# A graph attention layer: the first 80 gathers fetch raw x rows, K, V and Q are made in one pass, and results are stored inside the loop

### Which function is being tuned?

```python
h = jnp.maximum(_layernorm(x, axis=-1), 0.0)
Qh = (h @ WQ + bQ).reshape(n, H, D)      # K and V likewise
Eh = (edge_attr @ WE + bE).reshape(-1, H, D)
score = Kh[src] * Qh[dst] * inv_sqrt_d * Eh
score = jnp.exp(jnp.clip(score.sum(-1, keepdims=True), -5.0, 5.0))
msg = Vh[src] * score
wV = jax.ops.segment_sum(msg, dst, num_segments=n)
return x + wV.reshape(n, H * D)
```

### What was edited?

Source indices of the first 10,240 edges (10 blocks) are loaded first of all, and GpSimd's first 80 gathers fetch raw rows of x (256 bytes) by them, ahead of any table. These edge rows then go through the node pass as ten further chunks (10 to 19, of 128 x 8 rows): they are normalised, projected to K and V, and copied into slots 0 to 9. The pass makes K, V and Q of a node chunk together; its matmuls contract over 64 rows, with one half of the partitions for each of the two blocks of a pair, where those of before contract over 128 rows with zero blocks in the weights. VectorE now scales the normalised rows, which GpSimd did. The index work is spread over the chunks. The loop has 16 slots, twelve of them in the space of the accumulator, and is unrolled 16 times. TensorE now sums messages into a window of 64 nodes per partition half, a product with a small shift matrix carries what the next window shares, VectorE adds x, and the sync engine stores each window in the loop, in order, four blocks behind; x windows are loaded again for this. The accumulator's zeroing and the final transposes go.

```diff
+EARLY = 10
+EARLY_LOADS = [(0, 1), (1, 3), (3, EARLY)]
...
-UNROLL = 4
-EARLY = UNROLL - 1
+UNROLL = 16
+HOT = 4
 NITER = NSUPER // UNROLL
+STORE_LAG = 4
...
+            load_early_idx(0)
+            load_x_rows(0)
+            load_early_idx(1)
+            load_x_rows(1)
+            load_x_rows(2)
+            load_early_idx(2)
+            load_x_rows(3)
+            sp.wait_ge(weights_loaded, 16 * 6)
+            load_x_rows(4)
...
+            for c in range(NCHUNK):
+                s = c % 2
+                sp.wait_ge(rows_copied, FIRST_PAIR[c + 1])
+                for a, b in CUTS:
+                    sp.dma_start(kv_v[a:b, c * CT:(c + 1) * CT, :], kvq_out[a:b, s, :, 0:2 * F]).then_inc(kv_stored[s], 16)
+                for a, b in CUTS:
+                    sp.dma_start(q_v[a:b, c * CT:(c + 1) * CT, :], kvq_out[a:b, s, :, 2 * F:]).then_inc(q_stored[s], 16)
...
+            def store_window(sup, s, half, base, first):
+
+                if half == 0:
+                    sp.wait_ge(win_added, sup + 1)
+                    sp.sem_inc(store_begun, 1)
+                if not (first and half == 0):
+                    sp.wait_ge(win_stored[1 - half], 16 * (sup + half))
+                sp.dma_start(out[bass.ds(base, WINDOW), :], out_win[s][half * WINDOW:(half + 1) * WINDOW, :]).then_inc(win_stored[half], 16)
+
+            def loads(sup, first_edge, k, store, first=False):
+                s = k % 2
+                if store:
+                    done = window_bases(sup - STORE_LAG)
+                    store_window(sup - STORE_LAG, s, 0, done[0], first)
+                base = window_bases(sup)
                 sp.wait_ge(attrT_done, sup - 1)
-                load_attr(first_edge, k % 2)
+                load_attr(first_edge, s)
                 sp.wait_ge(qe_done, sup - 1)
-                load_q(base, k % 2)
-
-            sp.wait_ge(base_loaded, 32)
-            first_bases = [sp.value_load(base_i[0:1, g:g + 1], min_val=0, max_val=N - 1) for g in range(2 * HALVES)]
-            sp.wait_ge(pad_stored, 16)
+                load_q(base, s)
+                if store:
+                    store_window(sup - STORE_LAG, s, 1, done[1], first)
+                sp.wait_ge(win_added, sup - 1)
+                load_x(base, s)
...
-            def scale(c, s, slot_used):
-                pool.wait_ge(rstd_done, c + 1)
-                if slot_used:
-                    pool.wait_ge(hT_done, c - 1)
-                nc.gpsimd.tensor_tensor(
-                    h_sb[s].rearrange("p (t f) -> p t f", f=F), centred[:, bass.ds(c * CF, CF)].rearrange("p (t f) -> p t f", f=F),
-                    rstd[:, bass.ds(c * CT, CT)][:, :, None].to_broadcast([NP, CT, F]), ALU.mult).then_inc(h_done, 1)
...
+            for n, (j, end) in enumerate(EARLY_LOADS):
+                pool.wait_ge(early_idx_loaded[n], 16)
+                for early in range(j, end):
+                    for t in range(TILES):
+                        g, half = t // HALVES, t % HALVES
+                        pool.indirect_dma_start(x_edge[early][:, t * F:(t + 1) * F], None, x,
+                                                bass.IndirectOffsetOnAxis(early_idx[:, early * HALVES + half, g:g + 1], 0)).then_inc(x_gathered[early], 16)
...
             for s in range(2):
                 pool.wait_ge(kv_stored[s], 32 * (NCHUNK // 2))
-            for k in range(UNROLL):
+            for k in range(EARLY, UNROLL):
+                if SLOT_AT[k] < RW:
+                    pool.wait_ge(src_cast, 1)
+                elif SLOT_AT[k] < 2 * RW:
+                    pool.wait_ge(rel_made, GQ)
                 gather(k, k, False)
             with pool.If(any_outside(pool) < 1):
-                pool.wait_ge(h_again, NCHUNK)
-                for k in range(EARLY):
-                    gather(UNROLL + k, UNROLL + k, False)
-                for k in range(EARLY, UNROLL):
-                    gather(UNROLL + k, k, True)
-                with pool.Fori(2, NITER) as i:
+                with pool.Fori(1, NITER) as i:
                     for k in range(UNROLL):
                         gather(UNROLL * i + k, k, True)
...
+            def keep_edges(j):
+                if j in SLOT_AT and 2 * RW <= SLOT_AT[j] < 4 * RW:
+                    act.wait_ge(idx_turned, GQ if SLOT_AT[j] < 3 * RW else 2 * GQ)
+                for a in range(EPAIRS):
+                    pair = FIRST_PAIR[NCHUNK + j] + a
+                    act.wait_ge(rows_done, pair + 1)
+                    nc.scalar.copy(kv[j][:, 2 * a:2 * a + 2, :],
+                                   node_ps[pair % NODE_BUFS][:, :, 0:2 * F]).then_inc(rows_copied, 1)
...
+            def carry_on(sup):
+                for half in range(HALVES):
+                    act.wait_ge(win_summed, HALVES * sup + half + 1)
+                    rows = slice(half * WINDOW, (half + 1) * WINDOW)
+                    nc.scalar.copy(carry[rows, :], win_ps[rows, :]).then_inc(carried, 1)
...
+            def add_x(sup, s, loads, stored):
+
+                dve.wait_ge(win_summed, HALVES * (sup + 1))
+                dve.wait_ge(carried, HALVES * (sup + 1))
+                dve.wait_ge(x_win_loaded[s], 32 * loads)
+                if stored:
+                    dve.wait_ge(win_stored[1], 16 * (sup - 1))
+                nc.vector.tensor_tensor(out_win[s][:], win_ps, x_win[s][:], ALU.add).then_inc(win_added, 1)
...
+            def project_h(c):
+                pe.wait_ge(hT_copied, c + 1)
+                rows, width = rows_at(c)
+                cols = slice(0, 3 * F) if c < NCHUNK else slice(0, 2 * F)
+                n_cols = cols.stop
+                for a in range(width // (2 * F)):
+                    pair = FIRST_PAIR[c] + a
+                    if pair >= NODE_BUFS:
+                        pe.wait_ge(rows_copied, pair - NODE_BUFS + 1)
+                    for blk in range(2):
+                        nc.tensor.matmul(node_ps[pair % NODE_BUFS][0:rows, blk, 0:n_cols], ones3[:, 0:rows], b3[:, cols], start=True, stop=False)
+                    for blk in range(2):
+                        half = slice(blk * F, (blk + 1) * F)
+                        last = nc.tensor.matmul(node_ps[pair % NODE_BUFS][0:rows, blk, 0:n_cols], hT_sb[half, c % 2, a, 0:rows], w_node[half, blk, cols],
+                                                start=False, stop=True)
+                    last.then_inc(rows_done, 1)
...
+            FIRST_TURN = 6
+            for c in range(NALL + 1):
+                if c < NALL:
+                    turn_h(c)
+                if c == 1:
+                    pe.wait_ge(weights_loaded, 16 * 6)
+                    pe.wait_ge(bias_split, 1)
+                turn = c - FIRST_TURN
+                if 0 <= turn < 2 * GQ:
+                    turn_index(turn)
+                if c >= 1:
+                    project_h(c - 1)
+                if turn == 2 * GQ + 2:
+                    count_outside()
+            pe.wait_ge(rows_copied, NCOPIES)
...
-                sum_by_node(msg[k % 2], onehot[k], True)
+                    pe.wait_ge(win_added, sup)
+                    pe.wait_ge(carried, HALVES * sup)
+                    pe.wait_ge(shift_built, HALVES * sup + 1)
+                else:
+                    pe.wait_ge(shift_built, 1)
+                for g in range(G):
+                    last = nc.tensor.matmul(win_ps[lower, :], onehot[k % HOT][:, g, 0, :], msg[k % 2][:, g, 0, :], start=g == 0, stop=first and g == G - 1)
+                if not first:
+                    last = nc.tensor.matmul(win_ps[lower, :], shift[upper, :], carry[upper, :], start=False, stop=True)
+                last.then_inc(win_summed, 1)
+                for g in range(G):
+                    if g == G - 1:
+                        pe.wait_ge(carried, HALVES * sup + 1)
+                    nc.tensor.matmul(win_ps[upper, :], onehot[k % HOT][:, g, 1, :], msg[k % 2][:, g, 1, :], start=g == 0, stop=False)
+                nc.tensor.matmul(win_ps[upper, :], shift[lower, :], carry[lower, :], start=False, stop=True).then_inc(win_summed, 1)
```

More of the change, by code:

```diff
@@ L68 @@
 NWINDOW = -(-N // WINDOW)
-UNROLL = 4
-EARLY = UNROLL - 1
+UNROLL = 16
+HOT = 4
 NITER = NSUPER // UNROLL
+STORE_LAG = 4
 assert GP * GQ == NGROUP and NITER * UNROLL == NSUPER and OVERLAP % G == 0
 assert NP * NPP == N and NCHUNK * CT == NPP and NCHUNK % 2 == 0
-assert NCHUNK // 2 - 1 == GQ
+NALL = NCHUNK + EARLY
+EPAIRS = TILES // 2
+NODE_BUFS = 2
+FIRST_PAIR = [PAIRS * c for c in range(NCHUNK)] + [PAIRS * NCHUNK + EPAIRS * j for j in range(EARLY + 1)]
+NCOPIES = FIRST_PAIR[-1]
+assert EARLY < UNROLL and CUTS[-1][1] == NP
 def build(nc, x, src, dst, edge_attr, WQ, bQ, WK, bK, WE, bE, WV, bV, out):
     kv_table = nc.dram_tensor("kv_table", (N, 2 * F), FP32).ap()
-    q_table = nc.dram_tensor("q_table", (N + WINDOW, F), FP32).ap()
+    q_table = nc.dram_tensor("q_table", (N, F), FP32).ap()
     ctx = ExitStack()
@@ L110, in build @@
         x_sb = sb("x_sb", [NP, NPP * F])
[L111 to L121, removed]
```

(204 more changed lines are left out.)

506 lines of the change are left out of this document (219 added, 287 removed).

### What did one profiled run look like?

How to read it: one execution, slowest core, us unless ns; L and a number is a source line. 1 busy time by engine, 2 the same in 40 slices (tenths; PEclk the granted TensorE clock), 3 DMA queues, 4 the chain that set the end, 5 groups by cost and what they waited for, 6 DMA issues and landing times.

```text
span 2245.7 us, 33130 instructions
## 1 busy us (share of the span) xinstructions
PE 1485.5 (66%) x9062; PEld 1233.3 (55%) x9062; DVE 928.8 (41%) x1972; ACT 346.4 (15%) x771; POOL 1612.9 (72%) x1705
## 2 busy tenths in 40 slices
PE   7998666566666666666665665766666666666656
PEld 3566555455555555555554555655555555555546
DVE  5316444434444344443434434343443444444343
ACT  3422111111111111111111111111111111111110
POOL 4347777777777777777777777777777777777772
PEclk9859777787768777778778778777776776876885
DMA  5324233333323233333333323333233333332332
GB/s 136 99 80 110 80 84 82 80 83 80 84 79 84 79 84 84 78 84 80 82 84 79 84 78 84 84 79 83 79 83 79 84 83 78 84 84 79 83 80 78
DMA packets 149755, 188.56 MB, mean 84 GB/s; under 512 B 64925, under 2 KB 118410, under 8 KB 149616
## 3 DMA queue, kind: packets, MB, share of 16 engines
q0 software_dynamic: 53472, 109.27, 18.9%
q1 hardware_dynamic: 96245, 79.12, 12.4%
q10 hardware_dynamic: 24, 0.00, 0.0%
HBM read 175.43 MB, written 12.82 MB: 84 GB/s over the span
## 4 chain that ended last, share of the span: by engine, by line
POOL 47%; issue 19%; DVE 13%; DMA 10%; PE 8%; ACT 1%; DVEq 1%; POOLq 1%; SPq 0%; ACTq 0%
POOL kv L365 47%; DMA kv<-kv_table,idx_slot 10%; PE bank L804 3%; DVE prod L683 3%; DVE msg L692 3%; DVE logits L687 3%; DVE prod L675 2%; PE bank L803 1%; PE wide L952 1%; ACT wide L505 1%; DVE clipped L689 1%; PE wide L793 1%; PE wide L804 1%; DVE idx_slot L626 1%; DVEq L626 0%
## 5 line engine op out<-in xcount | busy, mean ns | idle before, releaser
L365 POOL DMA_INDIRECT kv<-kv_table,idx_slot x1640 | 1561.5, 952 | 520.3 <-issue 472.3
L882 PE MATMUL wide<-onehot,msg 128*64 128x64 f32 x3328 | 345.6, 283 | 716.9 <-DVE acc L708 710.6
L882 PEld LDWEIGHTS wide<-onehot,msg 128*64 128x64 f32 x3328 | 309.5, 191 | 761.8 <-DVE acc L708 754.0
L626 DVE COPY idx_slot<-src_idx 128x8 uint32 (+1 forms) x212 | 41.1, 196 | 833.8 <-DMA kv<-kv_table,idx_slot 833.7
L872 PE MATMUL bank<-w_edge,attrT 128*128 128x128 f32 x1664 | 317.8, 350 | 0.0
L872 PEld LDWEIGHTS bank<-w_edge,attrT 128*128 128x128 f32 x1664 | 271.8, 248 | 69.0 <-issue 69.0
L495 ACT COPY attrT<-wide 128x512 f32<-128x512 f32 x208 | 121.7, 585 | 1035.3 <-PE wide L864 1035.3
L909 PE MATMUL bank<-q_win,onehotT 128*128 128x128 f32 x1664 | 268.6, 315 | 1.8 <-DMA q_win<-q_table 1.8
L909 PEld LDWEIGHTS bank<-q_win,onehotT 128*128 128x128 f32 x1664 | 252.1, 231 | 2.1 <-issue 2.1
L864 PE MATMUL wide<-ident,attr 128*128 128x128 f32 x832 | 211.2, 403 | 1.7 <-issue 1.7
L897 PE MATMUL wide<-ident,onehot 128*128 128x128 f32 x832 | 190.1, 374 | 0.0
(11 more groups left out here) (90 smaller groups left out, 551.7 us busy)
## 6 DMA issues: line engine op xcount, KB each, us to landing
attr<-in_edge_attr SPq DMA_DIRECT2D x208, 256.0 KB
kv<-kv_table,idx_slot POOLq DMA_INDIRECT x1640
q_win<-q_table SPq DMA_DIRECT2D x416, 16.0 KB
kv_table<-kv_out SPq DMA_DIRECT2D x10, 560.0 KB
q_table<-q_out SPq DMA_DIRECT2D x10, 280.0 KB
out<-x_sb SPq DMA_DIRECT2D x5, 448.0 KB
x_sb<-in_x SPq DMA_DIRECT2D x3, 560.0 KB
x_sb<-in_x SPq DMA_DIRECT2D x1, 1120.0 KB
```

Source lines behind the costliest of these rows:

```text
L365: pool.indirect_dma_start(kv[k][:, t, :], None, kv_table, bass.IndirectOffsetOnAxis(idx_slot[k][:, t:t + 1], 0)).then_inc(kv_gathered[k], 16)
L882: last = nc.tensor.matmul(sum_ps[0:F, block * WINDOW:(block + 1) * WINDOW], messages[:, g, half, :], hot[:, g, half, :], start=g == 0 and ...
```

### What were the times without the change?

| what | value |
|---|---|
| time, median of 3 runs (lowest to highest) | 2236.04 us (2226.84 to 2248.43) |
| the profiled execution: its time, its span | 2247.54 us, 2245.7 us |
| busy over the span: GpSimd, TensorE, VectorE, ScalarE | 72%, 66%, 41%, 15% |
| chain that ended last: GpSimd, issue, VectorE, DMA, TensorE | 47%, 19%, 13%, 10%, 8% |
| mean busy share of the DMA engines, 0 to 20 us and in the loop | 0.73, 0.31 |
| one chunk of the K and V pass (TensorE from 59.98 to 68.75 us) | 8.8 us |
| one chunk of the Q pass, about 99 to 149 us | 6.1 us |
| granted TensorE clock: 0 to 80 us, 80 to 100, 100 to 160, in the loop | 1.00, 0.85, 0.50, 0.75 to 0.76 |
| first blocks of the loop: sums by node start | 173.95, 179.00, 184.24 us |
| last gather starts, span ends | 2209.96, 2245.7 us |

### What was expected?

The prediction took GpSimd's 1,664 gathers to bound the kernel: 5 us start + 2,090 us gathers + 14 us idle + 13 us tail = 2,122 us, range 2,100 to 2,168 us.

### What happened to the run time?

Run time went down by 5.7%.

The changed kernel takes 2107.53 us (median of 4, 2106.80 to 2108.02); the kernel before takes 2232.43 us (median of 4, 2226.84 to 2248.43). The ratio is 0.9426 (0.9386 to 0.9467). The forecast was 2,122 us. The profiled execution took 2107.94 us, over a span of 2106.1 us.

What follows compares the result with a forecast made beforehand.

Steps and rivals of the forecast that it cites:

- a start at 5 us: GpSimd's first gather: moves to about 5 us, when a first load has landed.
- 2,090 us of gathers: GpSimd over the whole kernel: all 1,664 gathers stay, 208 blocks taking 2,090 us.
- 14 us of idle: GpSimd between gathers: 6 us until the tables are stored, 8 us more for block 0's messages.
- 13 us of tail: After the last gather: its landing, 6 us of scores and sums, some 4 us of store.
- the pace of the gathers: GpSimd in the loop: a gather starts every 1.25 us, so a block takes 10.05 us.
- The side-by-side products: Node pass on TensorE: 64-row products in two partition halves may run side by side, 8 to 9 us a chunk.
- the lack of overlap: Node pass, halves not overlapping: about 13 us a chunk, tables near 140 us, idle about 55 us, time 2,165 us.
- The falling clock: Node pass on TensorE: the last chunks are slower as the clock falls, within 8 to 9 us a chunk.
- The edge chunks: Between node pass and loop: ten chunks, some 6 us each, let the loop begin near 170 us.
- Block 16: GpSimd's gathers at block 16: wait for block 0's messages, 8 us more idle.
- The pace of the loop: The loop: its pace stays, since sums, carry and stores fit in 10 us a block.
- the strongest way to the other side: Unrolled loop falls behind the gathers: 10.8 us a block, not 10.05; 2,270 us. Slower by over 1%: chance 0.02.

### Why was the prediction right?

**The main cause.** GpSimd's 1,664 gathers, 1.25 us each, bound both kernels, so what counts is when they start, what stops them and what follows. The change starts them at 2.9 us instead of 94 (75 in another execution of the kernel before), because the first 80 need no table. With these 80 taken out and all the rest of the change kept, GpSimd first waited until 113.8 us, and the kernel took 2206.2 us (one execution) instead of 2107.5: the raw gathers are worth 99 us of the gain of 125. The other 26 us, against the median of the kernel before (its executions run from 2,227 to 2,262 us), come from the rest of the change, although it stores the tables later. Against the one profiled execution of the kernel before, whose span is 41 us longer than without raw gathers, these are 26 us of idle, 21 us of tail and 14 us of pace, less 20 us of later start.

**The sum, term by term.** The prediction added a start at 5 us, 2,090 us of gathers, 14 us of idle and 13 us of tail, 2,122 us. Measured: 2.9, 2,078, 10 and 15 us, with which the profile's span is 2,106. The start, the idle time and the tail each came within 4 us. The idle time did so by luck: 6 us were expected until the tables are stored and 8 us until the first slot is free, and 10 and 1 us were measured; the two misses cancel. The mis-sized term is the pace of the gathers: I took 10.05 us a block from the kernel before, and it was 9.99, because a gather's instruction takes 944 ns and not 952. That is 12 of the 15 us by which the forecast was high. Two profiles of the kernel before show 952 ns, and every kernel with the change shows 944, with 16 or 8 slots and with or without raw gathers. So the change brings it; what in it does was not tried and stays open.

**The side-by-side products.** The prediction expected that contracting over 64 rows in two halves lets both products of a pair run at once, 8 to 9 us a chunk of nodes. This held: a chunk took 8.4 us and a pair's products 0.94 us, against 1.57 us with 128 rows at the same time of the pass and at the same speed (transposes of 426 and 421 ns). The Trainium skill, "TensorE: Matmul & The Clock Gate", Part 3 on packing small matmuls, says that products in distinct row groups overlap; the trace agrees, with this 0.94 against 1.57 us.

**What the products would cost otherwise.** The prediction priced the lack of overlap at 13 us a chunk and 2,165 us. This step was wrong. With full rows the kernel took 2,096.5 us (median of four executions, 2,096.2 to 2,100.2), 11 us less than with halves. Its first chunk, at the slow speed, did take 11.7 us. But from about 34 us on TensorE ran at a quicker speed there, 0.85 us for a pair's products and 270 instead of 426 ns for the very same transposes, and with halves it never did before the loop. I had read one speed from a profile in which TensorE was slow for most of the pass. So the forecast's own 8 to 9 us a chunk fits partly by luck: it was priced at the slow speed, and the changed kernel happened to stay there.

The slow speed is that of the lower level of the clock: transposes of the same shape took 415 ns in the kernel before where the granted clock read 0.50, and 270 ns at the quick speed. The granted clock nevertheless reads 1.00 in the early slow stretches of every profile, so there the durations decide. The same skill page, Part 1, describes two levels of TensorE's clock, 1.2 and 2.4 GHz, and says that busy stretches bring the higher one. The two durations fit the two levels; but in the changed kernel TensorE was busy without a gap from 40 to 160 us and did not reach the higher one. Why 64-row products keep it low was not tried and stays open.

**The falling clock.** I expected the last chunks to slow because in the kernel before the granted clock had fallen from 1.00 to 0.50 between 80 and 100 us. This step was wrong too. The granted clock reads 1.00 until 180 us, but the transposes took 424 to 432 ns from the first chunk to the last, so TensorE was slow throughout and had nothing to fall from. It turned quick only at 171 us, in the second block of the loop: four transposes of edge features took 0.60 us after 1.11 us in the first block. The edge chunks took 5.3 us, 6.0 with the index work among them, where 6 was expected, and the loop began at 165.5 us instead of 170. Block 16 therefore waited 1 us for its slot and not 8.

**The slots.** With 8 slots and 7 raw blocks the kernel took 2,172.6 us: GpSimd stood 41 us until the tables were stored and 35 us more until the first slot came free. Raw gathers need free slots behind them, enough for the time in which the edge rows are projected.

**The pace of the loop.** The prediction held that sums, carry and stores fit into a block's gathers; as the strongest way to the other side it named a loop that falls behind them, at 10.8 us a block. It fitted, but by little. The loop's own pace is 9.26 us a block against the gathers' 9.99, and it is the sync engine's serial round that sets it. Issuing the same x windows in four transfers instead of two made the blocks 10.14 us and the kernel 2,259.2 us (one execution), slower than the median of the kernel before, 2,232.4. The 16 slots hide the round only because it is shorter than the gathers' pace: the loop starts 16 blocks behind and catches up after some 190 of the 208 blocks. So the rival's mechanism is real and 0.7 us away. That the chain of the changed kernel shows 45% of the sync engine's queue is this catching up; a faster round alone should change the time little, since from there on the gathers end last (not tried).

### What carries over to other kernels?

Where one engine's fixed amount of work bounds a kernel, look for a part of it that needs nothing made on chip, start with that, and make what it skipped (here K and V of those rows) on engines with time to spare; but give it slots for as long as that takes. When a store, reload or address read moves into the loop, add up the serial round of the issuing engine and its waits and set it beside the bounding pace: an engine that shows no busy time can be one small transfer away from the bound. A price per matmul is only good for the speed at which TensorE ran when it was measured, so look for identical instructions with different durations before using a mean, also where the granted clock reads the same.

### What did the runs show of the hardware that was not expected?

- TensorE runs identical instructions at two speeds while the granted clock reads 1.00: a 128x256 fp32 product's record 711 or 430 ns, a transpose 416 to 426 or 270 ns. At a granted clock of 0.50 the transpose takes 415 ns. One profile of the kernel before turned quick at about 28 us, another at about 70 us, and its first gather moved by 18 us with it.
- Products over 64 rows in two halves kept the slow speed for their whole pass in all four profiled kernels that have them (600 ns a record); products over 128 rows of the same pass became quick at about 34 us in both profiles taken. The whole kernel is 11 us faster with the full rows, although at the slow speed the halves save 0.6 us a pair.
- An indirect gather of 128 rows takes 944 ns plus a 0.30 us gap whether the rows are 256 bytes of x or 512 bytes of the table.
